# Graph layer and slice attention on one core: the slice weights are normalised on ScalarE, eight scaled copies per tile

## What was changed

The 128x512 product on VectorE is gone. In its place ScalarE makes eight copies of 128x64, one per head, each with the head's reciprocal as scale, one value per partition. The waits for the buffer and for the reciprocals move with it to ScalarE, in the loop, in the general path and in the order of the last four tiles; VectorE keeps the reciprocals.

```diff
--- before.py
+++ after.py
@@ -782,14 +782,6 @@
 
             dve.wait_ge(inv_ok, t + 1)
             nc.vector.tensor_scalar(inv[:, 0, :], inv[:, 0, :], real[:, 0:1], None, ALU.mult).then_inc(real_ok, 1)
-        if n == S_SW:
-
-            behind(dve, swT_ps, t)
-            behind(dve, tok_ps, t)
-            dve.wait_ge(inv_ok, t + 1)
-            if not general and isinstance(t, int) and t == TILES - 1:
-                dve.wait_ge(real_ok, 3)
-            nc.vector.tensor_tensor(heads(sw[:, :]), heads(softmax_in(t, general)[2]), per_head(inv[:, 0, :]), ALU.mult).then_inc(sw_ok, 1)
 
     def deviation(act, t):
 
@@ -821,6 +813,18 @@
                                      bias=from_least[:, h:h + 1], accum_out=to_tot[:, h:h + 1])
         e.then_inc(ex_ok, 1)
 
+    def weights(act, t, general=False, last=False):
+
+        behind(act, swT_ps, t)
+        behind(act, tok_ps, t)
+        act.wait_ge(inv_ok, t + 1)
+        if last:
+            act.wait_ge(real_ok, 3)
+        from_ex = softmax_in(t, general)[2]
+        for h in range(H):
+            e = nc.scalar.activation(sw[:, h * G:(h + 1) * G], from_ex[:, h * G:(h + 1) * G], ACT.Copy, scale=inv[:, 0, h:h + 1])
+        e.then_inc(sw_ok, 1)
+
     def copy_swT(act, i, k, general=False):
         t = i if general else i * TPT + k
         act.wait_ge(swT_ps, t + 1)
@@ -837,6 +841,8 @@
             copy_xT(act, t)
         if n == S_EXP:
             exponentials(act, t)
+        if n == S_SW:
+            weights(act, t)
         if n == S_SWTC:
             copy_swT(act, i, k)
 
@@ -972,6 +978,7 @@
             deviation(act, t)
             copy_xT(act, t)
             exponentials(act, t, True)
+            weights(act, t, True, last)
             copy_swT(act, t, 0, True)
 
         several(act, TILES, tile)
@@ -1219,6 +1225,7 @@
 
                 a, b, c, d = range(TILES - 4, TILES)
                 deviation(act, b)
+                weights(act, a)
                 copy_xT(act, b)
                 copy_hT(act, d)
                 deviation(act, c)
@@ -1226,11 +1233,14 @@
                 exponentials(act, b)
                 copy_xT(act, c)
                 deviation(act, d)
+                weights(act, b)
                 copy_xT(act, d)
                 exponentials(act, c)
                 copy_swT(act, *divmod(b, TPT))
+                weights(act, c)
                 exponentials(act, d)
                 copy_swT(act, *divmod(c, TPT))
+                weights(act, d, last=True)
                 copy_swT(act, *divmod(d, TPT))
             with act.Else():
                 general_act(act)
@@ -1306,18 +1316,18 @@
 
                 a, b, c, d = range(TILES - 4, TILES)
                 steps(b, S_AGGR)
-                steps(a, S_INV, S_SW)
+                steps(a, S_INV)
                 steps(b, S_XN)
                 steps(c, S_DEG, S_XS, S_STATS, S_AGGR)
                 steps(b, S_MIN)
                 steps(c, S_XN)
                 steps(d, S_OWNADD)
-                steps(b, S_INV, S_SW)
+                steps(b, S_INV)
                 steps(d, S_DEG, S_XS, S_STATS, S_AGGR)
                 steps(c, S_MIN)
                 steps(d, S_XN, S_MIN)
-                steps(c, S_INV, S_SW)
-                steps(d, S_INV, S_REAL, S_SW)
+                steps(c, S_INV)
+                steps(d, S_INV, S_REAL)
             with dve.Else():
                 general_dve(dve)
             dve.wait_ge(tok_ps, TILES)
```

## The computation

```python
x = x + gnn(layernorm(x), ...)                       # gathers, messages, segment sums
# slice attention on layernorm(x):
slice_weights = softmax((x_mid @ W_slice + b_slice) / temp, axis=-1)   # (B, H, N, G), H = 8, G = 64
slice_norm = slice_weights.sum(axis=2)
slice_token = einsum('bhnc,bhng->bhgc', fx_mid, slice_weights)
slice_token = slice_token / (slice_norm[..., None] + 1e-05)
...                                                  # small attention between the tokens
out_x = einsum('bhgc,bhng->bhnc', out_slice, slice_weights)
```

## Where the time went without the edit

| what | value |
|---|---|
| median of 3 runs | 2481.69 us (2479.55 to 2484.1) |
| profiled execution, its own time | 2481.9 us |
| its span in the trace | 2479.8 us |
| PE busy | 2258.5 us (91%) |
| POOL busy | 1671.1 us (67%) |
| DVE busy | 1334.3 us (54%) |
| ACT busy | 684.2 us (28%) |

### Profiler output for the unedited kernel

One profiled execution on the slowest core, in us unless ns is written; L12 is line 12 of the kernel. 1 busy time (PEld: TensorE's weight loads), 2 busy tenths in 40 slices (PEclk: granted clock), 3 DMA queues, 4 the chain that ended last, 5 costly groups with the idle time before them and its releaser, 6 DMA issues. The chain is left out here.

```text
span 2479.8 us, 50370 instructions
## 1 busy us (share of the span) xinstructions
PE 2258.5 (91%) x13280; PEld 1955.5 (79%) x13280; DVE 1334.3 (54%) x4774; ACT 684.2 (28%) x2396; POOL 1671.1 (67%) x1797
## 2 busy tenths in 40 slices
PE   1578999999999999999999999999999999998999
PEld 0367888888888888888888888888888888886888
DVE  6645555655555555555555555555555655552322
ACT  6502332322323332232323323222323332212000
POOL 0077777777777777777777777777777777770550
PEclk9979999999999999999999999999999999999999
DMA  8643444444444444444444444444444444442992
GB/s 274 222 141 115 137 137 137 137 137 137 130 137 136 137 137 137 138 137 132 134 137 138 136 137 136 137 138 132 133 137 138 138 136 137 136 130 75 358 365 77
DMA packets 166731, 370.77 MB, mean 150 GB/s; under 512 B 38072, under 2 KB 83655, under 8 KB 166408
## 3 DMA queue, kind: packets, MB, share of 16 engines
q0 software_dynamic: 79968, 218.47, 30.8%
q1 hardware_dynamic: 72328, 135.72, 15.8%
q10 hardware_dynamic: 14112, 12.85, 1.5%
HBM read 302.67 MB, written 64.23 MB: 148 GB/s over the span
## 5 line engine op out<-in xcount | busy, mean ns | idle before, releaser
L1174 POOL DMA_INDIRECT a_rows<-table,a_idx x1649 | 1579.5, 958 | 502.3 <-issue 418.9
L1347 PEld LDWEIGHTS ap_chunk<-a_spot,a_rows 128*128 128x128 f32 x6664 | 877.8, 194 | 247.2 <-issue 107.6
L1347 PE MATMUL ap_chunk<-a_spot,a_rows 128*128 128x96 f32 x6664 | 912.2, 278 | 132.1 <-DMA a_rows<-table,a_idx 98.6
L1271 DVE TENSOR_TENSOR acc<-acc,ap_chunk 128x192 f32 x1666 | 584.8, 351 | 798.2 <-PE ap_chunk L1347 681.5
L1363 PE MATMUL ap_acc<-w_sb,acc 128*128 128x257 f32 x3136 | 762.9, 386 | 0.0
L1363 PEld LDWEIGHTS ap_acc<-w_sb,acc 128*128 128x128 f32 x3136 | 569.5, 192 | 67.0
L1252 DVE TENSOR_SCALAR a_spot<-a_count,keys 128x96 f32<-128x96 f32 x1666 | 346.1, 282 | 2.2 <-issue 1.6
L820 ACT ACTIVATE s_ex<-sp_lg,s_least 128x64 f32<-128x64 f32 x776 | 231.1, 324 | 346.5 <-DVE s_least L776 346.5
L804 ACT ACTIVATE s_xT<-sp_x 128x256 f32<-128x256 f32 x98 | 37.6, 383 | 721.3 <-PE sp_x L864 721.3
L886 PE MATMUL sp_tok<-s_xn,s_sw 128*128 128x256 f32 x784 | 190.9, 387 | 2.1 <-DVE s_sw L792 2.1
L1200 ACT ACTIVATE acc<-acc 128x2048 f32<-128x2048 f32 x91 | 173.9, 1912 | 38.1 <-DVE s_deg L747 35.6
(11 more groups left out here) (167 smaller groups left out, 1145.1 us busy)
## 6 DMA issues: line engine op xcount, KB each, us to landing
mid<-s_sx SPq DMA_DIRECT2D x98, 384.0 KB, 2.9
o_sl<-mid SPq DMA_DIRECT2D x98, 384.0 KB, 14.2
a_rows<-table,a_idx POOLq DMA_INDIRECT x1666, 2.8
p_x<-in_x SPq DMA_DIRECT2D x14, 896.0 KB, 7.3
table<-p_hn SPq DMA_DIRECT2D x14, 896.0 KB, 6.3
s_bs<-in_x SPq DMA_DIRECT2D x98, 128.0 KB, 3.4
s_hrow<-table SPq DMA_DIRECT2D x98, 128.0 KB, 4.1
out<-o_ot ACTq DMA_DIRECT2D x98, 128.0 KB, 5.3
```

Of the source, the lines that this page charges most:

```text
L1174: pool.indirect_dma_start(out=rows[:, c, :], out_offset=None, in_=table, in_offset=bass.IndirectOffsetOnAxis(ap=idx[:, k, c:c + 1], axis=0 ...
L1271: nc.vector.tensor_tensor(a, a, part.rearrange("p (a l) -> p a l", l=LOC), ALU.add).then_inc(added, 1)
L1347: e = nc.tensor.matmul(p_chunk[:, pair % BANKS, at:at + KEYS], rows[:, c, h * P:(h + 1) * P], spot[:, c, :], start=True, stop=True)
```

## Forecast, written ahead of the run

The prediction took POOL's gathers to set the main pass's pace, with TensorE nearly full beside them. It summed 2481.7 + 0 (loop) + 1.3 (last four tiles) to about 2483 us, range 2479.5 to 2487.

## Measured

Faster: a run takes 0.52% less time than it did.

The changed kernel takes 2467.41 us (median of 5 runs, 2466.81 to 2470.17) against 2479.55 us before (5 runs, 2478.41 to 2484.1, the three of the table above among them): ratio 0.9948, 95% interval 0.9937 to 0.9959, so about 0.5% faster. No change had been forecast. The profiled execution of the changed kernel took 2470.17 us, with a span of 2466.9 us against 2479.8 us; it is the slowest of its five.

The account below looks back on a forecast made before the run.

Parts of the forecast that it names:

- The step that failed: Main pass: gathers on POOL issue as before, since weights ready at about 1017.2 us change no wait; 0.0 us over 98 tiles.
- POOL paces the loop: Main pass: gathers on POOL set the pace, 955 ns each, the next 0.30 us later; 17 per tile, 21.2 us.
- the copies fit into ScalarE's idle time: Loop: the eight copies cost nothing, as ScalarE idles 7.32 us up to its next copy.
- The copies' price: ScalarE: 0.84 ns a column plus 0.17 us fixed, so 0.22 us per 64-column copy and 1.8 us for eight.
- The last four tiles: After the loop: TensorE goes on about 1.9 us earlier, three serial normalisations each 1.1 us longer; last token sum +1.3 us.
- The strongest rival: Loop: ScalarE's longer burst delays xT copy or clearing every period, 1.1 us over 98 tiles, about 2590 us; slower: chance 0.06.

## Afterwards

### Why the prediction was wrong

**Main cause.** The kernel got faster, 2467.4 us from 2479.6 us, because POOL's gathers are no longer held up by VectorE. POOL issues them one behind the other every 1.25 us and so sets the pace of the main pass. Before the change VectorE multiplied two SBUF tensors of 128x512 for each tile, in 0.68 us. A gather that began while such a product ran, and came 126 ns into its work before the product was over, did not go on until it had ended: 44 of the 98 products held a gather so, and those gathers took 15.4 us more than the usual 946 ns each. Where the gather began first, it went on beside the product. In the two traces the last gather starts 15.4 us earlier after the change. With an unused product of the same size added to the changed kernel on VectorE, in the old place and with both inputs in SBUF, the kernel took 2487.2 us; with one of its inputs in PSUM instead, 2469.6 us. And with the real product left on VectorE, cut into eight short operations that read one SBUF tensor each, it took 2471.8 us, although VectorE was 74 us busier than before. So the cause is that a long product on VectorE takes both inputs from SBUF, and it is neither VectorE's load nor ScalarE's part.

The page "SBUF — State Buffer" of the Trainium skill, section "Who interferes with whom", says that a VectorE instruction with two SBUF inputs contends with a GpSimd instruction that reads SBUF, and that the one that comes second is blocked until the first has finished. The runs agree: the gathers that were held ended 0.82 us (median) after the product, however long that was, and a gather that had begun first was not held to the product's end. The same section tells of a probe in which such a product did not stall DMAs, and infers that writing descriptors needs the write interface, which the product does not take; here the gathers, whose lists of row numbers lie in SBUF, were stalled, and the measurement decides. That it is the reading of these lists which waits is not shown.

**The step that failed** is "the gathers issue as before: 0.0 us over 98 tiles". The forecast took the time between the gathers' starts in the loop as unchanged by the move. That POOL paces the loop was right, and so was that VectorE's time as such is not on its path and that the copies fit into ScalarE's idle time (in the changed kernel the next copy still waits 5.64 us for TensorE). But from the gathers' mean of 955 ns and a pitch of 1.25 us a constant was made. It was a median of 946 ns and a tail up to 1.49 us, and the difference of mean and median, 958 - 946 = 12 ns on each of 1649 gathers, is 20 us, most of which the change removed. Minimum, median and maximum of the gathers in the kernel before (942, 946 and 1485 ns) would have led to the 47 that took over 1.15 us, 44 of which began during the product that the change removes.

**The copies' price**, forecast at 0.22 us for one and 1.8 us for eight, was 0.33 us for one and 2.02 us for eight (medians): each is longer than the estimate, but they overlap. The sum came near for that reason and not for the estimate's own.

**The last four tiles**, forecast at +1.3 us up to the last token sum, from TensorE going on earlier for the one tile and three longer normalisations in series: the direction was right. To the end of the last token sum the two profiles show 38.1 us against 37.3 us, +0.8 us, but a second profile of the changed kernel has 42.0 us. TensorE pauses 1.94, 2.59 and 2.61 us for the last weights there. What was left out is TensorE's clock: in the stretch from the last chunk to the end of the token stage it was granted 0.93 and 0.91 of its speed in two profiles, against 0.97 before. With the last tiles alone put back on VectorE it was granted 1.00, that stretch took 66.5 us in place of 71.9 and 73.8 us, and the kernel 2465.4 us beside 2471.2 us on the same chip, with intervals that overlap. In the profiles the whole change is so a gain of 17 us up to the end of the gathers' work and a loss of about 4 to 6 us behind it. Of the loss 0.7 to 1.7 us are longer waits of TensorE, near the forecast of 1.3 us, and the rest is the same products at a lower clock. Why the clock was lower is open.

**The strongest rival**, ScalarE's longer burst in every period (2590 us), did not come: POOL's pause between gathers stayed at 0.30 to 0.32 us, so no gather in the loop was issued later for it.

### What to carry to other kernels

Where POOL issues the DMAs that set the pace, look at the minimum, median and maximum of their issue time, and at what VectorE runs beside the long ones: a product with both inputs in SBUF costs there by its length and not by VectorE's load, and faster than in proportion (0.68 us of it cost 15.4 us over the pass, 1.21 us cost 59.3 us). Reading one input from PSUM, moving the work to ScalarE, or cutting it into eight pieces of 249 ns with one SBUF tensor each took that away here. One SBUF tensor alone is not enough: tensor_scalar operations with one, 0.26 to 0.41 us long (medians), held gathers too. Where an order for the end of a pass is tuned on its own, look at it apart from the loop: here the loop gained by the move, and the last four tiles were slower in every profile that had it than with one product each on VectorE.

### What the runs showed of the hardware that was not expected

- A gather on POOL was held by a VectorE product of two SBUF tensors that began before it, and not by one with a PSUM input: 15.5 us over 53 meetings against 0.02 us over 55. By these times the gather waits about 126 ns after its start (946 - 820 ns, an estimate), and it ends 820 ns (median) after the product.
- Where the gather began first or the two began within 11 ns of each other, it was not held to the product's end. Of the 98 products of the kernel before, 14 began between 11 ns before and 48 ns after a gather's start: these gathers took 942 to 950 ns, and the products 684 to 733 ns, with a median of 682 ns for all.
- Tensor_scalar operations with one SBUF tensor, 128x96 and 128x255, held gathers in the same way, 99 of them in the kernel before, for 4.3 us in all; there too the gather ended about 820 ns after the operation.
- Eight tensor_scalar operations of 64 columns from SBUF to SBUF, 249 ns each (median) and overlapping, cost the 94 gathers that began within them 0.9 us in the whole pass.
- In the changed kernel TensorE was at half of its clock from 2267 to 2270 us, a granted clock of 0.50, that is 1.2 GHz, after 3.40 us without work, and 24 products took 5.46 us in place of 2.92 us. Where the last tiles stayed on VectorE the pause at this place was 1.30 us and the clock stayed at 1.00, 2.4 GHz. A pause alone does not decide it: in that kernel TensorE also paused 3.69 us for the normalised rows, up to 2249.69 us, and the granted clock from 2246 to 2253 us was 1.00.
